# Splitting the fully connected weights at the end of self-attention, and taking a sequence's query features ahead of the exponentials

### What does this kernel compute?

```python
x = x + attn(layernorm(x))                      # self-attention
# cross-attention: query = layernorm(x), keys and values = context
z = einsum('nshd,ed->nshe', y, fm_w) + fm_b     # for values, keys, query
feature = concatenate([exp(z), exp(-z)], -1)
attn = softmax(einsum('nqhd,nkhd->nhqk', q, k) / sqrt(512), -1)
out = einsum('nhql,nlhd->nqhd', attn, v).reshape(N, S, 1024)
x = x + out @ fc_w.T + fc_b                     # the fully connected product
x = x + experts(layernorm(x))
```

### What was edited?

All four casts of the weights (high parts) go to ScalarE's program at steps 22 to 25 of self-attention's last chunk, behind the last probabilities that it takes out. Three of the four subtractions (low parts) go to VectorE's program behind sequence 1's normalisation; the fourth comes ahead of the first step of cross-attention, as its space is still in use before. In cross-attention ScalarE takes a query feature of sequence 2 ahead of the step's exponentials, not behind them. The SyncE loads of the experts' weights still wait for all low parts.

```diff
 (self-attention, constants)
+    FC_HIGH_AT, FC_LOW_AT = (22, 23, 24, 25), (19, 20, 21)
...
 (self-attention, VectorE)
+            def low_fc(i):
+                dve.wait_ge(cross.fc_high, i + 1)
+                nc.vector.tensor_tensor(cross.fc_split[:, 1, cross.fc_piece(i)], cross.fc[:, cross.fc_piece(i)],
+                                        cross.fc_split[:, 0, cross.fc_piece(i)].bitcast(F32), ALU.subtract
+                                        ).then_inc(cross.fc_low, 1)
...
                 if n - LAST in NORM_AT:
                     b = NORM_AT.index(n - LAST)
                     normalise(B + b, b, cross.xn)
+                if n - LAST in FC_LOW_AT:
+                    low_fc(FC_LOW_AT.index(n - LAST))
...
 (self-attention, ScalarE)
+                if n - LAST in FC_HIGH_AT:
+                    i = FC_HIGH_AT.index(n - LAST)
+                    act.wait_ge(cross.fc_loaded, 16)
+                    nc.scalar.copy(cross.fc_split[:, 0, cross.fc_piece(i)], cross.fc[:, cross.fc_piece(i)]
+                                   ).then_inc(cross.fc_high, 1)
...
 (cross-attention, VectorE)
+            low_weights(FC_PIECES - 1)
             for n in range(STEPS + TAIL):
                 if n < STEPS:
                     greatest(n)
-                if n < FC_FIRST:
-                    low_weights(n)
                 if 0 <= n - 1 < STEPS:
                     invert(n - 1)
-                if FC_FIRST <= n < FC_PIECES:
-                    low_weights(n)
...
 (cross-attention, ScalarE)
-            def high_weights(i):
-                some = slice(i * PAIRS // FC_PIECES, (i + 1) * PAIRS // FC_PIECES)
-                nc.scalar.copy(fc_split[:, 0, some], fc[:, some]).then_inc(fc_high, 1)
-
-            act.wait_ge(fc_loaded, 16)
-            for i in range(FC_FIRST):
-                high_weights(i)
             for n in range(STEPS + TAIL):
...
                     if use[0] == "w":
                         high_output(use[1])
+                    elif use[0] == "z":
+                        query_features(*use[1:])
                 if n < STEPS:
                     exponentiate(n)
-                if n < FC_PIECES - FC_FIRST:
-                    high_weights(n + FC_FIRST)
                 for use in pieces(n - 1):
                     if use[0] == "ex":
                         take_for_experts(use[1])
-                    elif use[0] == "z":
-                        query_features(*use[1:])
...
 (cross_space: the split's tensor is named beside fc and fcb, over space of self-attention)
+        cross.fc_split = ahead.enter_context(nc.sbuf_tensor("cross_fc_split", [P, 2, PAIRS, D], F32R))
```

More of the change, by code:

```diff
@@ L778, in cross_attention @@
     AHEAD, TURN_LAG, WEIGH_LAG, FC_LAG = 2, 3, 4, 7
-    FC_PIECES, FC_FIRST = 4, 2
+    FC_PIECES = cross.FC_PIECES
     added_at = lambda u: C * u + FC_LAG + C
@@ L828, in cross_attention @@
         kexp, vfeat, xn, xnT, qexp = cross.kexp, cross.vfeat, cross.xn, cross.xnT, cross.qexp
-        sb("fc_space", [P, PAIRS * D]), sb("fcb_space", [P, D])
-        fc, fcb = cross.fc, cross.fcb
-        fc_split = sb("fc_split", [P, 2, PAIRS, D], F32R)
+        sb("fc_space", [P, PAIRS * D]), sb("fcb_space", [P, D]), sb("fc_split_space", [P, 2 * PAIRS * D])
+        fc, fcb, fc_split = cross.fc, cross.fcb, cross.fc_split
         ctrl, tie = sb("ctrl", [P, C, ES]), experts.tie
@@ L846, in cross_attention @@
         ps_m = [ps(f"ps_m{i}") for i in range(SHARED)]
-        fc_loaded, fcb_loaded = cross.fc_loaded, cross.fcb_loaded
+        fcb_loaded = cross.fcb_loaded
         ctrl_loaded, f_loaded, zeroed = sem("ctrl_l"), sem("f_l"), sem("zeroed")
@@ L860, in cross_attention @@
             sem(n) for n in ("top_r", "ntop_r", "exp_d", "rtotal_r", "prob_r"))
-        fc_high, fc_low, o_high, x_biased = (sem(n) for n in ("fc_high", "fc_low", "o_high", "x_biased"))
+        fc_high, fc_low, o_high, x_biased = cross.fc_high, cross.fc_low, sem("o_high"), sem("x_biased")
         block = ctx.enter_context(nc.Block())
@@ L1143, in low_weights @@
                 dve.wait_ge(fc_high, i + 1)
-                some = slice(i * PAIRS // FC_PIECES, (i + 1) * PAIRS // FC_PIECES)
+                some = cross.fc_piece(i)
                 nc.vector.tensor_tensor(fc_split[:, 1, some], fc[:, some], fc_split[:, 0, some].bitcast(F32),
@@ L1861, in cross_space @@
     cross.xnT = [sb("xnT", [P, D // P, L]), cross.turned[:, 0]]
-    cross.fc_loaded, cross.fcb_loaded = (space.enter_context(nc.semaphore("cross_" + name)) for name in ("fc_l", "fcb_l"))
+    cross.fc_loaded, cross.fcb_loaded, cross.fc_high, cross.fc_low = (
+        space.enter_context(nc.semaphore("cross_" + name)) for name in ("fc_l", "fcb_l", "fc_high", "fc_low"))
+    PAIRS = D // DK // 2
+    cross.FC_PIECES = 4
+    cross.fc_piece = lambda i: slice(i * PAIRS // cross.FC_PIECES, (i + 1) * PAIRS // cross.FC_PIECES)
     with ExitStack() as ahead:
         cross.fc, cross.fcb = (ahead.enter_context(nc.sbuf_tensor("cross_" + name, size, F32))
-                               for name, size in (("fc", [P, D // DK // 2, D]), ("fcb", [P, D])))
+                               for name, size in (("fc", [P, PAIRS, D]), ("fcb", [P, D])))
+        cross.fc_split = ahead.enter_context(nc.sbuf_tensor("cross_fc_split", [P, 2, PAIRS, D], F32R))
 def decoder_layer(nc, x, ctx_1024, attn, xattn, ffn, ident, out):
```

### What did one profiled run look like?

The page is one execution under the profiler, slowest core; times in us unless marked ns, Lnnn a source line. Parts: engine busy times, 40 slices in busy tenths (PEclk is TensorE's granted clock), DMA queues, the critical chain, the costliest instruction groups (busy, mean ns, idle before and its releaser), DMA issues. The chain is left out here.

```text
span 463.3 us, 9633 instructions; the slowest of 8 cores (456.5 to 463.3 us)
## 1 busy us (share of the span) xinstructions
PE 423.6 (91%) x3406; PEld 305.4 (66%) x3406; DVE 290.7 (63%) x633; ACT 294.7 (64%) x817; POOL 101.4 (22%) x123
## 2 busy tenths in 40 slices
PE   7889999979997999999895879999999979999875
PEld 5678885747674667587533556777777655799642
DVE  4585568667876787788747624655675466301595
ACT  2436468869786878697858646666666235534673
POOL 2520100011101110110113613344445243000036
PEclk9799999999998999999999889999999999999999
DMA  8867902866376628474001640330000049733406
GB/s 221 245 149 166 223 0 64 192 177 139 75 168 183 144 47 182 136 172 156 0 1 26 160 159 3 82 101 1 2 2 0 1 105 304 236 105 92 140 4 183
DMA packets 34078, 52.67 MB, mean 114 GB/s; under 512 B 5247, under 2 KB 13567, under 8 KB 34031
## 3 DMA queue, kind: packets, MB, share of 16 engines
q1 hardware_dynamic: 34031, 52.06, 43.2%
HBM read 33.17 MB, written 2.10 MB: 76 GB/s over the span
## 5 line engine op out<-in xcount | busy, mean ns | idle before, releaser
L663 ACT ACTIVATE sa_prob<-sa_prob,sa_top 128x512 f32<-128x512 f32 x128 | 92.2, 721 | 44.1 <-DVE sa_top L562 42.9
L562 DVE CUSTOM_DVE_ANT_0 sa_prob<-sa_ps_s,sa_bias 128x512 f32<-128x512 f32 x128 | 85.7, 687 | 23.5 <-PE sa_ps_s L365 11.9
L375 PEld LDWEIGHTS sa_ps_t<-shared_ident,sa_prob 128*128 128x128 f32 x512 | 60.7, 142 | 37.9 <-ACT sa_prob L663 14.6
L375 PE MATMUL sa_ps_t<-shared_ident,sa_prob 128*128 128x128 f32 x512 | 78.6, 278 | 2.5 <-ACT shared_y L498 2.4
L365 PE MATMUL sa_ps_s<-sa_stack 128*128 128x512 f32 x128 | 60.8, 477 | 4.6 <-DVE sa_top L562 4.0
L1025 PE MATMUL ca_ps_f<-ca_fc_split,ca_oT 128*128 128x512 f32 x192 | 53.2, 413 | 1.2 <-DVE tokens L1152 1.2
L498 DVE COPY shared_y<-sa_ps_t 128x512 f32<-128x512 f32 x62 | 42.7, 689 | 17.2 <-PE sa_ps_t L375 16.9
L1218 ACT ACTIVATE ca_prob<-ca_ps_s,ca_ntop 128x120 f32<-128x120 f32 x128 | 44.6, 366 | 4.5 <-DVE ca_ntop L1124 4.2
L297 POOL TENSOR_TENSOR tokens<-tokens,sa_o 128x512 f32<-128x512 f32 x8 | 10.2, 1278 | 169.3 <-DVEq L579 169.3
L915 POOL TENSOR_TENSOR ca_prob<-ca_prob,ca_rtotal 128x480 f32<-128x480 f32 x32 | 33.6, 1050 | 61.9 <-DVE ca_rtotal L1130 61.9
L335 PE MATMUL sa_ps_m<-early_xT_high,sa_w_parts 128*128 128x512 f32 x128 | 44.1, 412 | 0.8 <-DVE sa_xT_low L585 0.8
(11 more groups left out here) (165 smaller groups left out, 747.6 us busy)
## 6 DMA issues: line engine op xcount, KB each, us to landing
sa_stack<-sa_split SPq DMA_DIRECT2D x128, 128.0 KB, 2.4
shared_y<-in_f SPq DMA_DIRECT2D x32, 256.0 KB, 6.7
sa_bias<-in_skewed SPq DMA_DIRECT2D x16, 448.0 KB, 7.9
late_f<-in_f SPq DMA_DIRECT2D x24, 256.0 KB, 4.9
cross_fc<-in_fc SPq DMA_DIRECT2D x1, 2048.0 KB, 11.3
late_f_last<-in_f SPq DMA_DIRECT2D x8, 256.0 KB, 5.7
tokens<-in_x SPq DMA_DIRECT2D x4, 256.0 KB, 4.1
sa_raw<-in_wq SPq DMA_DIRECT2D x4, 256.0 KB, 5.5
```

The costliest lines, as they stand in the source:

```text
L375: tr = nc.tensor.transpose(ps_t[m % 3][:, t * P:(t + 1) * P], prob[:, h % PROBS, t, j * P:(j + 1) * P], ident[:])
L562: nc.vector.tensor_tensor_reduce(prob[:, hh % PROBS, t, :], ps_s[n % 3][:], bias[:, h % BIASES, off:off + L], -1.0, -LOWEST, ALU.add, ALU.min,
L663: nc.scalar.activation(tile, tile, ACT.Exp, bias=top[:, n % (2 * T):n % (2 * T) + 1], scale=-1.0, accum_out=total[:, cc, t, a:a + 1]).then ...
```

### How long did it take before?

| | us |
|---|---|
| metric, median of 3 | 465.07 |
| the profiled execution, its own time | 465.18 |
| its span on core 2, the slowest | 463.3 |
| spans of the 8 cores | 456.5 to 463.3 |
| PE, DVE, ACT busy in the span | 423.6, 290.7, 294.7 |

### What was predicted before the run?

No single engine was taken to bound the seam, but the alternation of VectorE and ScalarE. 0.3 us of cost less 3.2 and 1.5 us gave -4.4 us, from 465.07 to 460.7 us, range 458.2 to 463.8.

### Faster or slower?

The edit saved 1.3% of the run time.

The changed kernel takes 459.25 us (median of 4 runs, 456.52 to 460.63) against 465.04 us for the kernel before: a ratio of 0.9866 with a 95% interval of 0.984 to 0.9893, so 5.8 us less. Run again beside the experiments it took 458.84 us, ratio 0.9856 (0.9806 to 0.9906).

The account below looks back on a forecast made before the run.

Parts of the forecast that it names:

- The sum: Whole kernel: 0.3 - 3.2 - 1.5 = -4.4 us, from 465.07 to 460.7 us.
- gains ahead of the busy stage would last: From 290 us TensorE is busy all the time, so time won ahead of that should last to the end.
- the casts fit into ScalarE's wait: Before the seam to cross-attention, ScalarE idles 4.11 us until the weighed values are there; four casts take about 4.0.
- The way to a slower kernel that was feared: Casts overrun, later exponentials delay scores, the expert layer does not absorb it: 467.5 us; slower by over 0.5%, chance 0.04.
- the subtractions would cost 0.3 us at the end of self-attention: VectorE's three subtractions last until 237.8, then the reciprocal; scaling moves from 237.76 to about 238.0, costing 0.3 us.
- the splitting would bring 3.2 us: Cross-attention's first steps lose casts and subtractions; first feature product moves from 256.05 to about 253: 3.2 us.
- the two later casts: First cross-attention steps: with the subtractions they delay the maxima and sequence 2's token copies; the first two were nearly hidden.
- the query features ahead of the exponentials would bring 1.5 us: Cross-attention: banks returned about 1.4 us sooner, where TensorE waited 2.38 us; exponentials 0.7 us later, mostly with slack; 1.5 us counted.
- the 1.4 us of four exponentials: Cross-attention on ScalarE: query features ahead of the exponentials give their bank back about 1.4 us sooner.
- a granted clock of 0.80: First 17 us of cross-attention: the clock quoted beside VectorE 13.57, ScalarE 13.06 and TensorE 11.46 us busy.

### Why was the prediction right in direction and short in size?

The prediction was 460.7 us, in a range of 458.2 to 463.8, and the kernel takes 459.25, with 458.84 in the second measurement. The gain forecast was 4.4 us; timed, it is 5.8. In the profiles all of it lies in one stage, from the first scores of cross-attention to the first output added to the tokens, here called the stretch: 42.4 us before, 34.8 and 35.4 after (medians of the 8 cores), so 7.6 and 7.0 us less. The sum thus found the place but little more than half of what the stretch gained, and that the time came within 1.5 us of it is in part luck: a gain of 7.6 us in the time would have been 457.4 us, outside the range. The main cause of the measured outcome: TensorE's three long waits in the first steps of cross-attention (2.39, 2.53 and 2.38 us) became 1.00 and 1.83 us and the third went, and with them went most of the time at half the clock (10.2 us of the stretch on every core before, 3.4 us on six of the eight after). Idle time in the stretch fell from 8.7 to 3.6 us and the same TensorE work from 33.8 to 31.2 us.

- **That gains ahead of the busy stage would last: right.** From the first added output on, all stages keep their length within 0.6 us, 12.4, 24.7, 49.0, 1.0 and about 87 us.
- **That the casts fit into ScalarE's wait: right.** Four took 3.91 us in a wait of 4.11. The way to a slower kernel that was feared, casts that overrun, later exponentials that hold up the scores and an expert layer that ends later, did not come about: the expert layer took 86.8 us after 87.3.
- **That the subtractions would cost 0.3 us at the end of self-attention: too much.** They took 3.49 us and not 3.6, the reciprocal of the sums followed, and the scaling started 5.53 us behind the normalisation, 5.54 before. The cost was 0.0 us.
- **That the splitting would bring 3.2 us: nearly.** Moved alone it brought 2.8 us in the stretch (ratio 0.9943), of which 2.5 are waits. The first feature product came 2.5 us sooner, not 3.2 (6.90 us behind the first scores on core 2, 9.43 before). The forecast took the subtractions out of VectorE's program and let all behind them move up, but with two of them gone VectorE waits 0.79 us for ScalarE's first exponentials, ahead of the reciprocal of their sums and of both copies; before it had no such wait. That is read from the rows and was not tried. Naming the two later casts as in the way too was wrong: with the subtractions put back and the casts left out of cross-attention the waits were 2.38 and 2.96 us and the stretch 37.9 us, against 2.39, 2.97 and 37.6 us with only the features moved.
- **That the query features ahead of the exponentials would bring 1.5 us: this is the term that was mis-sized.** Moved alone they brought 4.8 us in the stretch and a ratio of 0.9915 (0.9878 to 0.9952), by the stretch more than the splitting, though the intervals of the two ratios overlap. The mechanism was the one named, a bank given back sooner, but by more than the 1.4 us of four exponentials that the prediction counted. Ahead of the feature's exponential ScalarE also had a wait of 1.19 us for the weighed values and their cast of 0.59 us; moved, it starts 1.48 us behind its product and no longer 4.27, so 2.8 us sooner (core 2). This took away both waits for such banks, 2.38 and 0.94 us, at a cost of small new ones (0.56 and 0.24 us, and 0.4 more in an early one): 2.1 us less idle time on core 2, 2.7 between the medians of the cores. The other 2.1 us is the clock, which the sum had left out.
- **The clock was seen and not priced.** The prediction quotes a granted clock of 0.80 in the first 17 us of cross-attention and gives it no term. Filling the three waits of the kernel before with matmuls that nobody reads kept it at 1.00 on all cores and took the time to 461.89 us, ratio 0.9935 (0.9915 to 0.9956), the stretch from 42.4 to 39.05 us, with the first feature product where it was (9.44 us behind the first scores, 9.43 before); TensorE's own work took 29.9 us and no longer 33.8. Of these 3.9 us the change as a whole recovers 2.5 in one profile and 1.9 in the other, since a slow spell is left on seven of the eight cores.

The Trainium skill, page "TensorE: Matmul & The Clock Gate", section "What's actually happening", says that the throttled state is the default and that activity releases it, with 1.2 and 2.4 GHz as the two levels. The trace agrees: a window at 0.50 around the end of the second of two waits of 2.39 and 2.53 us, products that take 2.04 us there and 1.02 us at 1.00, and a clock of 1.00 all through once the waits are filled.

What stays open: the timed gain, 5.8 us with an interval of about 5.0 to 7.4, is less than the stretch's 7.6 us in the profile taken with it; with the second measurement (7.0 us in the stretch, 6.7 us by the ratio) they agree. Nothing in the stages behind the stretch gives time back in either profile (173.8 and 174.1 us, 174.3 before). That the slowest core, which the time goes by, gains less than the median core in some executions is one reading, not shown. The splitting's share is uncertain by the clock: with it moved alone the stretch ran from 37.7 to 41.0 us over the cores.

### What carries over to other kernels?

A wait of TensorE in the middle of work can cost twice: its own length, and the slow clock behind it. Here waits of 2.4 us did, on all eight cores of the kernel before, two of 1.00 and 1.83 us close together did on seven of eight of the changed one, and single ones of 0.24 to 0.94 us did not. Price both, the second from rows of the same instruction at either clock (here 2.04 and 1.02 us). Where two engines alternate, look in each program's order at what stands ahead of the instruction that gives back a bank: moving a 0.7 us exponential ahead of four others, a cast and the wait before that cast took 4.8 us off the stretch, and taking four casts and three subtractions, 7.7 us of work, out of these steps took off 2.8 us. Count the waits ahead of the instruction as well as the work. And work moved from one engine counts only if its instructions stand ahead of something awaited: here the subtractions did, the casts did not.

### What did the runs show of the hardware that was not expected?

**The clock behind the same waits differs from core to core.** In the changed kernel idle time in the stretch (first scores of cross-attention to first added output) is 3.2 to 3.6 us on all cores, yet its length is 33.2 us where the granted clock was 1.00, 34.8 at 0.95 and 35.9 at 0.90. With only the splitting moved, the wait of 2.38 us was followed by the lower clock on six cores and not on the other two. With the three waits of the kernel before filled, all eight cores lay between 39.05 and 39.09 us. So part of the spread between cores and executions comes from here.

**A tiny VectorE instruction can wait for GpSimd.** The negation of 128x4 numbers takes 0.17 us, but 1.14 us where a GpSimd addition is under way. Rows of all engines, changed kernel, core 2:

```profile
249.88 1.26 POOL L934 TENSOR_TENSOR tokens<-tokens,cross_fcb 128x512 f32<-128x512 f32 x1
250.03 1.14 DVE L1137 TENSOR_SCALAR ca_ntop<-ca_top 128x4 f32<-128x4 f32 x1
...
251.21 0.36 ACT L1228 ACTIVATE ca_prob<-ca_ps_s,ca_ntop 128x120 f32<-128x120 f32 x1 [0.96 <-DVE ca_ntop L1137]
```

It starts inside the GpSimd instruction and ends 0.03 us behind that one's end (251.14 us). Over the eight cores of this profile, the nine negations that start inside such an addition take 1.04 to 1.14 us, and each ends 0.02 to 0.03 us behind it; the 200 that start with no GpSimd instruction under way take 0.17 us. The Trainium skill, page "SBUF — State Buffer", section "Who interferes with whom", has the two engines share a port pair: for an instruction of VectorE in a mode that uses two ports, which a tensor_scalar can enter, whoever issues first holds the pair for the whole instruction while the other is blocked. These rows look like that; no run here took the addition away. ScalarE waited 0.96 us for this maximum.

**A subtraction on VectorE doubles a GpSimd multiplication beside it.** In the kernel before, GpSimd's multiplication of the probabilities (L915) takes 1.88 us both times that a subtraction of the weights runs beside it, on all eight cores, and 0.98 to 1.20 us the other 30 times:

```profile
254.27 1.88 POOL L915 TENSOR_TENSOR ca_prob<-ca_prob,ca_rtotal 128x480 f32<-128x480 f32 x1 [0.18 <-DVE ca_rtotal L1130]
```

TensorE waited for neither of the two on core 2, so this is no part of the gain shown here.
